# Weight pieces already in place left out by an out-of-table index, and two places for w2, in an eight-core mixture-of-experts kernel

**Profiler page.** The page is one execution under the profiler, slowest core; times in us unless marked ns, Lnnn a source line. Parts: engine busy times, 40 slices in busy tenths (PEclk is TensorE's granted clock), DMA queues, the critical chain, the costliest instruction groups (busy, mean ns, idle before and its releaser), DMA issues. The chain is left out here.

```text
span 3818.5 us, 35419 instructions; the slowest of 8 cores (3758.5 to 3818.5 us)
## 1 busy us (share of the span) xinstructions
PE 2225.8 (58%) x12442; PEld 1206.5 (32%) x12442; DVE 649.7 (17%) x1260; ACT 497.6 (13%) x917; POOL 1036.4 (27%) x986
## 2 busy tenths in 40 slices
PE   2084765749291929383457409475665839292928
PEld 2033342415150514232223204333242415050513
DVE  7010111101010101013544511011110101010101
ACT  2010110101010101012334301010110101010101
POOL 1223241414141322302222222414141414141320
PEclk9997887869595969786778659788887969596969
DMA  8989999898989898922110178999999898989891
GB/s 200 164 133 172 148 154 160 147 158 143 166 136 167 135 184 125 179 44 72 56 48 26 45 137 128 178 146 161 161 149 161 144 164 141 168 135 175 137 184 22
DMA packets 236184, 520.47 MB, mean 136 GB/s; under 512 B 115536, under 2 KB 115536, under 8 KB 235856
## 3 DMA queue, kind: packets, MB, share of 16 engines
q0 software_dynamic: 126512, 450.04, 70.2%
q1 hardware_dynamic: 109504, 68.18, 9.7%
HBM read 806.65 MB, written 74.45 MB: 231 GB/s over the span
## 5 line engine op out<-in xcount | busy, mean ns | idle before, releaser
L728 PE MATMUL ps<-arena 128*128 128x512 bf16 (+1 forms) x3840 | 742.2, 337 | 1278.0 <-DMA arena<-arena 1278.0
L728 PEld LDWEIGHTS ps<-arena 128*128 128x128 bf16 x3840 | 379.5, 99 | 1562.0 <-issue 1312.2
L733 PE MATMUL ps<-arena 128*128 128x512 bf16 (+1 forms) x3840 | 726.2, 332 | 0.0
L785 DVE TENSOR_TENSOR arena<-ps,arena 128x512 bf16<-128x512 f32 (+1 forms) x480 | 272.2, 567 | 2301.9 <-PE ps L733 2296.1
L748 PE MATMUL psc<-arena 128*128 128x512 bf16 x2944 | 640.3, 379 | 0.0
L182 POOL DMA_INDIRECT arena<-w,idx x480 | 453.0, 944 | 652.9 <-PE ps L733 554.8
L764 ACT ACTIVATE arena<-ps 128x512 bf16<-128x512 f32 (+1 forms) x480 | 238.9, 498 | 2094.8 <-PE ps L728 2090.0
L733 PEld LDWEIGHTS ps<-arena 128*128 128x128 bf16 x3840 | 379.1, 99 | 274.0 <-issue 21.4
L748 PEld LDWEIGHTS psc<-arena 128*128 128x128 bf16 x2944 | 288.2, 98 | 344.3
L188 POOL DMA_INDIRECT arena<-w,idx x240 | 228.2, 951 | 244.4 <-PE psc L748 95.6
L195 POOL DMA_INDIRECT arena<-xnrows,gidx x92 | 88.8, 966 | 490.9 <-DMA arena<-arena 296.4
(11 more groups left out here) (207 smaller groups left out, 813.1 us busy)
## 6 DMA issues: line engine op xcount, KB each, us to landing
arena<-w,idx POOLq DMA_INDIRECT x720, 23.7
arena<-x SPq DMA_DIRECT2D x16, 512.0 KB, 5.4
xnrows<-arena SPq DMA_DIRECT2D x32, 256.0 KB, 2.2
arena<-x1acc SPq DMA_DIRECT2D x16, 512.0 KB, 4.6
y<-arena SPq DMA_DIRECT2D x16, 512.0 KB, 2.6
arena<-xnrows,gidx POOLq DMA_INDIRECT x92
arena<-arena SPq DMA_TRANSPOSE x92, 29.6
x1acc<-arena,sidx POOLq DMA_INDIRECT x46, 7.7
```

The lines of the kernel that those rows point to most:

```text
L728: mm = t.matmul(pa[:, 0:N], m.w13[c][:, dc * 128:(dc + 1) * 128], x[:, dc * N:(dc + 1) * N], start=(dc == 0), stop=(dc == NCH - 1))
L733: mm = t.matmul(pb[:, 0:N], m.w13[c][:, 1024 + dc * 128:1024 + (dc + 1) * 128], x[:, dc * N:(dc + 1) * N], start=(dc == 0), stop=(dc == NC ...
L785: v.tensor_tensor(m.h[:, c * 512:c * 512 + N], ps[2 * (n % 2) + 1][:, 0:N], m.sil[n % 3][:, 0:N], ALU.mult).then_inc(m.s_h, 1)
```

**Old kernel.**

- time, median of 3 runs: 3837.68 us (3825.07 to 3926.91)
- profiled execution, slowest core (1): 3818.5 us
- the eight cores in that execution: 3758.5 to 3818.5 us
- mean granted TensorE clock, core 1: 0.811
- PE busy / GpSimd busy / VectorE busy / ScalarE busy: 58% / 27% / 17% / 13%
- DMA queue of GpSimd, share of 16 engines: 70.2%
- DMA queue of SyncE, share of 16 engines: 9.7%
- read from HBM over the span: 806.65 MB

**Task.**

```python
# per core: x is (2048, 1024) f32; 8 experts, D_FF 2048, top 2
def ffn(x, gate_w, w1, w2, w3):
    probs = softmax(x @ gate_w.T)
    weights, idx = top_k(probs, 2);  weights /= weights.sum(-1)
    h = silu(x @ w1[e].T) * (x @ w3[e].T)          # for each expert e
    return sum over the two chosen e of weights[e] * (h @ w2[e].T)

x = x + 0.5 * ffn(layernorm(x), ...)
x = x + attn(layernorm(x), ...)   # causal, the 8 most similar earlier rows, then gelu
x = x + 0.5 * ffn(layernorm(x), ...)
```

**Modification.** Three things change together. The routing compares the expert of each block with that of the block before it, and where they are equal it adds 65536 to the w1/w3 indices of the block. The fetches get a bounds check (the last row of the table) that leaves out what lies beyond it, so the transfer is issued and its semaphore counted, but no row is asked for. For w2 there are now two sets of eight places instead of one: blocks 0 and 1 use the first, 2 and 3 the second, 4 and 5 the first again. A small block's w2 is left out when its expert is that of the large block before it, a large block's when its expert is that of the small block which last used the same set. The w2 pieces of large block i+2 are issued at the start of large block i, and no longer at the end of the block before. The buffers behind w2 move up in the arena.

```diff
+BEYOND = 65536.0
+def place(i):
+    return (i // 2) % 2
+
+def w2_count(gi):
+    return 16 * sum(place(g % NB) == place(gi % NB) for g in range(gi + 1))
...
-        self.w2 = [vbf(65536 + 4096 * i, 2048) for i in range(NW2)]
+        self.w2 = [[vbf(65536 + 32768 * j + 4096 * i, 2048) for i in range(NW2)]
+                   for j in range(2)]
...
         in_offset=bass.IndirectOffsetOnAxis(ap=m.idx13[:, i * NF + c:i * NF + c + 1], axis=0),
+        bounds_check=m.last13, oob_is_err=False)
...
-        out=m.w2[c], out_offset=None, in_=m.d_w2,
+        out=m.w2[place(i)][c], out_offset=None, in_=m.d_w2,
...
+        bounds_check=m.last2, oob_is_err=False)
...
+    curs = m.r8[29]
+    v.tensor_tensor(m.again13[:, 1:16], curs[:, 1:16], curs[:, 0:15],
+                    ALU.is_equal).then_inc(r.rt, 1)
+    v.wait_ge(r.rt, 86)
+    v.tensor_copy(m.again2[:, 1:16:2], m.again13[:, 1:16:2]).then_inc(r.rt, 1)
+    v.tensor_tensor(m.again2[:, 4:16:2], curs[:, 4:16:2], curs[:, 1:13:2],
+                    ALU.is_equal).then_inc(r.rt, 1)
...
+    v.scalar_tensor_tensor(m.from13, m.again13, BEYOND, m.from13, ALU.mult,
+                           ALU.add).then_inc(r.rt, 1)
+    v.scalar_tensor_tensor(m.from2, m.again2, BEYOND, m.from2, ALU.mult,
+                           ALU.add).then_inc(r.rt, 1)
...
+            g.reg_mov(m.last13, NE * NF * 128 - 1)
+            g.reg_mov(m.last2, NE * NW2 * 128 - 1)
...
             for c in range(NW2):
-                piece2(g, m, 0, c).then_inc(m.s_piece2[c], 16)
+                piece2(g, m, 0, c).then_inc(m.s_piece2[0][c], 16)
             for i in range(NB):
                 gi = b0 + i
                 y0 = tiles_before(gi)
+                if i % 2 == 0 and i + 2 < NB:
+
+                    if i >= 2:
+                        g.wait_ge(m.s_yp, y0)
+                    for c in range(NW2):
+                        piece2(g, m, i + 2, c).then_inc(m.s_piece2[place(i + 2)][c], 16)
...
-                    if n == len(tiles) - 1 and i + 1 < NB:
+                    if n == len(tiles) - 1 and i + 1 < NB and i % 2 == 0:
                         g.wait_ge(m.s_yp, y + 1)
                         for c in range(NW2):
-                            piece2(g, m, i + 1, c).then_inc(m.s_piece2[c], 16)
+                            piece2(g, m, i + 1, c).then_inc(m.s_piece2[place(i + 1)][c], 16)
```

More of the change, by code:

```diff
@@ L107, in __init__ @@
         self.idx2 = sb("idx2", [128, NB * NW2], U32)
+        self.from13 = sb("from13", [128, 16], F32)
+        self.from2 = sb("from2", [128, 16], F32)
+        self.again13 = sb("again13", [128, 16], F32)
+        self.again2 = sb("again2", [128, 16], F32)
         self.st = sb("st", [128, 24], F32)
@@ L123, in __init__ @@
         self.w13 = [vbf(4096 * i, 2048) for i in range(NF)]
-        self.w2 = [vbf(65536 + 4096 * i, 2048) for i in range(NW2)]
[L125 to L129, removed]
+        self.w2 = [[vbf(65536 + 32768 * j + 4096 * i, 2048) for i in range(NW2)]
+                   for j in range(2)]
+        self.xst = [vbf(131072 + 8192 * i, 4096) for i in range(2)]
+        self.h = vbf(147456, NF * 512)
+        self.sil = [vbf(163840 + 1024 * i, 512) for i in range(3)]
+        self.yst = [vf32(166912 + 4096 * i, D) for i in range(3)]
+        self.xg = [vbf(179200 + 2048 * i, D) for i in range(4)]
         self.xt = [vf32(155648 + 4096 * i, D) for i in range(4)]
@@ L170, in __init__ @@
         self.s_piece = ring(nc, es, "w13_", NF)
-        self.s_piece2 = ring(nc, es, "w2_", NW2)
+        self.s_piece2 = [ring(nc, es, f"w2{j}_", NW2) for j in "ab"]
         self.s_xg = ring(nc, es, "xg", 4)
@@ L183, in piece13 @@
         out=m.w13[c], out_offset=None, in_=m.d_w13,
-        in_offset=bass.IndirectOffsetOnAxis(ap=m.idx13[:, i * NF + c:i * NF + c + 1], axis=0))
+        in_offset=bass.IndirectOffsetOnAxis(ap=m.idx13[:, i * NF + c:i * NF + c + 1], axis=0),
+        bounds_check=m.last13, oob_is_err=False)
 def piece2(g, m, i, c):
     return g.indirect_dma_start(
-        out=m.w2[c], out_offset=None, in_=m.d_w2,
-        in_offset=bass.IndirectOffsetOnAxis(ap=m.idx2[:, i * NW2 + c:i * NW2 + c + 1], axis=0))
+        out=m.w2[place(i)][c], out_offset=None, in_=m.d_w2,
+        in_offset=bass.IndirectOffsetOnAxis(ap=m.idx2[:, i * NW2 + c:i * NW2 + c + 1], axis=0),
+        bounds_check=m.last2, oob_is_err=False)
 def gather(g, m, slot, st):
@@ L445, in route_vector @@
     v.wait_ge(r.rt, 85)
[L446 to L449, removed]
+    curs = m.r8[29]
[5 more added lines that the diff above has]
+                    ALU.is_equal).then_inc(r.rt, 1)
+    v.memset(m.again13[:, 0:1], 0.0).then_inc(r.rt, 1)
+    v.memset(m.again2[:, 0:4:2], 0.0).then_inc(r.rt, 1)
+    v.tensor_scalar(m.from13, curs, float(NF * 128), None, ALU.mult).then_inc(r.rt, 1)
+    v.tensor_scalar(m.from2, curs, float(NW2 * 128), None, ALU.mult).then_inc(r.rt, 1)
+    v.wait_ge(r.rt, 92)
+    v.scalar_tensor_tensor(m.from13, m.again13, BEYOND, m.from13, ALU.mult,
+                           ALU.add).then_inc(r.rt, 1)
+    v.scalar_tensor_tensor(m.from2, m.again2, BEYOND, m.from2, ALU.mult,
+                           ALU.add).then_inc(r.rt, 1)
+    v.wait_ge(r.rt, 94)
     v.tensor_tensor(m.idx13.rearrange("p (i c) -> p i c", c=NF),
-                    from13[:, 0:NB].unsqueeze(2).broadcast_to((128, NB, NF)),
+                    m.from13[:, 0:NB].unsqueeze(2).broadcast_to((128, NB, NF)),
                     m.row13.unsqueeze(1).broadcast_to((128, NB, NF)),
@@ L454, in route_vector @@
     v.tensor_tensor(m.idx2.rearrange("p (i c) -> p i c", c=NW2),
-                    from2[:, 0:NB].unsqueeze(2).broadcast_to((128, NB, NW2)),
+                    m.from2[:, 0:NB].unsqueeze(2).broadcast_to((128, NB, NW2)),
                     m.row2.unsqueeze(1).broadcast_to((128, NB, NW2)),
@@ L503, in _ @@
         def _(g):
+            m.last13 = g.alloc_register("last13")
+            m.last2 = g.alloc_register("last2")
+            g.reg_mov(m.last13, NE * NF * 128 - 1)
+            g.reg_mov(m.last2, NE * NW2 * 128 - 1)
             g.dma_start(out=m.gwt, in_=m.d_gw).then_inc(s_gw, 16)
@@ L744, in _ @@
                             t.wait_ge(m.s_h, NF * gi + f + 1)
-                            t.wait_ge(m.s_piece2[f // 2], 16 * (gi + 1))
+                            t.wait_ge(m.s_piece2[place(i)][f // 2], w2_count(gi))
                         for half in range(2):
@@ L749, in _ @@
                                           m.h[:, f * 512 + n * 128:f * 512 + (n + 1) * 128],
-                                          m.w2[f // 2][:, lo:lo + 512],
+                                          m.w2[place(i)][f // 2][:, lo:lo + 512],
                                           start=(f == 0), stop=(f == NF - 1))
```

**Predicted.** The prediction took weight transfers to bound the expert stages, with PE as the floor after the change. Gaining 55 us per pair over 14 pairs, 770 us, with 2 us for routing, gave 3,060 us, between 2,880 and 3,240 us.

**After the run.** Change in run time: -9.4%.

| | before | after |
|---|---|---|
| time, median | 3831.38 us (4 runs) | 3470.24 us (4 runs, 3460.76 to 3556.10) |
| ratio to the kernel before | | 0.9059, 95% interval 0.9024 to 0.9094 |
| profiled execution, cores | 3758.5 to 3818.5 us | 3268.0 to 3463.3 us |
| moved by the DMA engines, slowest core | 520.47 MB | 344.48 MB |
| DMA queue of GpSimd, share of 16 engines | 70.2% | 46.7% |

The two cores in the row on PE's waits are on time, and they move the same bytes.) The kernel is 9.4% faster. The forecast was 3,060 us, between 2,880 and 3,240: the direction was right, and of a forecast gain of 770 us only 361 came.

What follows compares the result with a forecast made beforehand.

Steps and rivals of the forecast that it cites:

- forecast gain of 770 us: Expert stages: 55 us gained per pair of blocks, over 14 pairs, 770 us in all.
- both expert stages are paced by DMA: Mixture-of-experts stages: cores run at the pace of weight transfers; per 203 us pair, DMA busy 94 to 95%, PE 127 us.
- about half of the weight pieces would be left out: Expert stages: of 15 blocks about 8 need new w1/w3 and w2, so nearly half of the weight traffic goes.
- PE's pause ahead of each large block: Ahead of each large block: PE's pause falls from 76 to 20 us; the block starts at about 65 us, not 120.
- the early fetch of w2: Large blocks: the prefetch of w2 for the next pair fits into the large block; no gain was counted for it.
- the skipped pieces still cost GpSimd about 0.95 us each to issue, off the path: GpSimd's issue of left-out weight pieces: about 0.95 us each, claimed to be off the path.
- The forecast's own sum: Small block: w1/w3 pieces at 2.9 us end at 55 us, about two of four transposes contended, large block at 65 us.
- The rival, that a piece left out costs as much as a real one,: Weight fetches: traffic stays, additional w2 prefetch and issues come on top, about 3,920 us; slower by over 2% had chance 0.03.

**Why the prediction was right in direction and wrong in size.**

The forecast said that both expert stages are paced by DMA, that about half of the weight pieces would be left out, that PE's pause ahead of each large block would shrink from 76 to 20 us, and that this gives 770 us. The main cause of the measured gain is indeed a shorter pause: 42 us on the mean of 14 (core 5), instead of 77 before (core 1); both are cores on which VectorE and ScalarE get PE's results on time, which those of one die in each profiled execution did not. The pieces left out were those forecast (336 of 720 on the slowest core). With every piece fetched again and the new order kept, the kernel took 3705.0 us, against 3827.5 before on the same chip and 3470.2 with the change. So about a third of the 361 us is the early fetch of w2 into its second place, and about two thirds is the traffic left out. In the traces the early fetch fills a stretch in which the DMA engines had been busy 58%; that this is how it gains was not tried apart. The forecast laid the whole gain to the traffic, and put the early fetch at nothing; that step was incomplete.

**The step that failed: "the skipped pieces still cost GpSimd about 0.95 us each to issue, off the path".** The issue costs 0.99 us and 0.27 us of gap, and eight of them, 10 us, stood on the path: between the end of a large block and the gather for the next one, and so ahead of the burst of sixteen w1/w3 pieces too. The forecast's own sum needs the burst to begin about 9 us after the small block's start (it ends at 55 us, with 2.9 us a piece) and the first slow transpose at about 11 us (two of some 22 us each by then). In one pair of core 5 (times from the end of the large block, which is the small block's start) the gather was issued at 12.8 us, the burst began at 17.8 us, and the first slow transpose ran from 20 us. The burst ended at about 75 us instead of 55; its pieces took some 3.5 us each beside the transposes, not 2.9. The next large block started at 79 us, not 65. From the first slow transpose on, the four took 59 us, and the sum had 54 for them.

**What the forecast did not see is that those 10 us decide over the whole pause.** A transpose is issued in 1.3 us when the engines are idle and takes some 20 us beside full weight pieces. With the gather moved ahead of the eight empty issues (4.8 us after the large block's end instead of 12.8) and the burst left about where it was (19.8 instead of 17.8), the transposes were through before the burst hurt them. The pause of 42 us went to nothing, a pair on core 1 took 125 us of pure matmul, and cores 1 and 2 ended at 2776.1 and 2783.9 us, against 3384.3 us for core 5 of the change, which moves the same bytes; the slowest core brought the kernel's time to 3218.7 us. With w1/w3 fetched only for the first block of a stage, and used for all later ones, the pauses went too. On the other side, with w2 fetched for every block the gather landed 11 to 15 us later and the pairs were no longer (169.1 and 168.4 us). So the pause comes from the burst, and goes when the transposes get in ahead of it; once they don't, they end about when the burst ends. With the gather early and the burst right behind it the transposes were slow again (the longest issue took 27.2 us), but there PE waited 253.9 us for w2 pieces inside the small blocks, so what the slow transposes cost by themselves isn't shown.

**Starts of the stages.** The forecast counted nothing for them. Eight more w2 pieces now go out ahead of the first large block, and it waits 142.4 us for its transposes instead of 115.5 (119.3 instead of 90.0 in the second stage). With those pieces fetched later, the starts took 115.5 and 90.4 us again; four cores ended 15 to 52 us earlier, but the slowest core did not, and the kernel's time stayed (3496.2 us, a ratio of 0.9136 with an interval that overlaps that of the change).

**The slowest core.** The sum for core 5: 770 us forecast, less 14 x 22 = 308 us of longer pauses, less 27 and 29 us at the starts, is 406 us. Its span with the change, 3384.3 us, is 434 us below the 3818.5 us of core 1 before, which was on time then and moves the same bytes; 428 us of that is the shorter wait for transposes (1278.0 to 850.1 us). The metric is the slowest core, and that was core 1, which went from 3818.5 to 3463.3 us, 355 us. With the change, its die is the one on which VectorE and ScalarE get PE's results late (the last section tells of it), and PE waits for VectorE, 243.3 us, beside 607.9 us for transposes. The forecast put this at nothing; it is 79 us between core 5 and core 1.

**The rival, that a piece left out costs as much as a real one,** is refuted for the engines (46.7% instead of 70.2% of their time on the weight queue) and true of GpSimd, where an issue takes 0.99 us, full or empty, since the bounds check is there, and took 0.94 us before.

**What to carry to other kernels.**

Leaving out a transfer by an index beyond the table saves its bytes, not its issue and not its place in the queue, so put nothing urgent behind such issues. Where many small packets (transposes) and a burst of large ones must both be done, issue the small ones first and give them their few microseconds alone; moving four gathers ahead of eight empty issues was worth 250 us of the kernel's time here, about 70% of what the whole change gained, and some 600 us on a core without late PE results. When a kernel is bound by DMA, look for the stretch in which the engines are not full: a second buffer and an earlier fetch of w2 gave 4% here with not one byte less.

**What the runs showed of the hardware.**

**Packets of two queues go turn by turn, also where one kind is about 15 times as large.** Queues of core 5 after, while transposes ran beside the burst, 2405 to 2435 us (packets, MB, share of the 16 engines):

```profile
q0 software_dynamic: 1426, 5.18, 96.6%
q1 hardware_dynamic: 1427, 0.35, 10.2%
```

One weight packet went for each packet of a transpose, while the bytes stand as 15 to 1; in the 22 us from 2405 us on it was 994 to 995. That would account for a transpose that is slowed more than tenfold (1.3 to some 20 us), while all transposes together take 10.2% of the engines from the burst. The Trainium skill, page "DMA: Bandwidth & Descriptors", section "Queues, rings and completion order", says that each engine takes the queues it has work for in turn, packet by packet. By that rule, the trace agrees: the two counts are equal.

**On the cores of one die, VectorE and ScalarE are let go late.** In each of these profiled executions the two engines waited on the four cores of one die for something that the trace can only call "remote" (the cores of the other die had little or none of it: with w1/w3 fetched once per stage, two of them had 63 and 64 us on VectorE). As nothing passes between the cores, and the instructions are those that wait for PE's results, this is read as completions of PE that arrive late; the trace doesn't name the signal. On core 5 with the gather issued first, for one, the matmuls before a VectorE step end at 2335.4 us, and the step starts at 2339.2 us. These are waits of core 5 with the gather issued first (us, times, longest); core 1 of the same execution has no wait of this kind:

```profile
DVE arena L826 <- remote: 391.4, 32, 22.2
PE ps L769 <- DVE arena L826: 257.5, 29, 20.1
```

The die changed: before it was cores 4 to 7, after cores 0 to 3. Before, the lateness hid in the pauses for DMA: core 4 had 254.1 us of it on VectorE, and the cores of its die ended no later than the others (medians 3795.8 and 3792.0 us). With the gather first, near PE's own pace, core 5 takes 3207.5 us and core 1, on the other die, 2776.1 us. What makes them late is not known; no run here bears on it.

**Which blocks share an expert matters beside how many pieces are left out.** With the change, cores 0 and 7 moved more than the slowest core, 365.44 and 357.06 MB against 344.48, and ended earlier, at 3294.5 and 3268.0 us. The last pair of core 7 shows it: its small block holds the expert of the large block that follows, so w1/w3 come in under a large block of 83 us, and the transposes later run alone.

```profile
3033.00:3116.00 83.00, 83.00 (x378) 37.29 (x377) 13.31 (x19) 11.62 (x19) 26.94 (x28) 0.98 1.00 177
```

```profile
3157.86 1.22 SPq L751
3159.17 1.54 SPq L751
3160.79 1.34 SPq L751
```

This is read from the trace and from the routing code; no run sets it apart.
